# A four-layer graph-attention kernel: the query term moves into the shift row, the isolation count goes, and the small work between the layers is reordered

## The diff under test

- The fp32r row of a tile now holds one value, the shift less 0.2 times the query term; the columns carry the query term times 0.8, so that `nshift` is max(0.2 best, shift). The rows of high and low parts, `query_rows`, `rows_high`, `row_low`, `heads_rows_low`, their DMAs and their waits go.
- The count (16 matmuls and one comparison) goes; a row without neighbours is told from its maximum (`alone`), and its replacement is the sum of the values, spread by four matmuls and scaled on POOL.
- The roots of the variances are taken on ACT (Ln, then Exp of -0.5 times it) in place of POOL's add and power, but for the halves of the first two layers that POOL still takes.
- ELU is Exp on ACT and two DVE operations (max and add, then min and add), where it was Exp and Relu on ACT and two on DVE.
- All 8 maxima of a half of the queries' first key half are taken ahead of the first tile (before: 4), so `MAX_FIRST` takes 4 pieces where it took 8.
- The diagonal's version for layer 2 is written into `mask_t` itself and put back for layer 3, so every tile has one mask matmul.
- On ACT the first ELU of layer 3's input stands ahead of layer 2's last exponential. On PE the turn of that half follows layer 2's loop, and layer 3's rows of the second half (`heads_rows(1)`) stand behind the first shift. Layer 3 turns back two tiles later.

```diff
...
         sp.wait_ge(s_ev["hrow"], ev("hrow", 3, c))
-        for kind in range(3):
-            sp.dma_start(row_d[kind, :, cut(c)], rowp[:, kind, cut(c)].bitcast(F32)).then_inc(s_stored[kind], 16)
+        for kind in range(2):
+            sp.dma_start(row_d[kind, :, cut(c)], rowp[:, kind, cut(c)]).then_inc(s_stored[kind], 16)
...
-            sp.wait_ge(s_stored[kind], 16 * 2)
+        sp.wait_ge(s_stored[1], 16 * 2)
         sp.dma_start(si8[3][n], row_d[1, n:n + 1, :].to_broadcast([P, NODES])).then_inc(s_si8[n], 16)
-        for k, at in enumerate((ROW_HIGH, ROW_LOW)):
...
     def place_shift(n, c):
         sp.wait_ge(s_shift[3], 2 * n + c + 1)
         for it in blocks(c):
-            sp.dma_start(rows_of[3][n][ROW_SHIFT:ROW_SHIFT + 1, it * P:(it + 1) * P].bitcast(F32),
+            sp.dma_start(rows_of[3][n][0:1, it * P:(it + 1) * P].bitcast(F32),
...
-    sp.wait_ge(s_half[2], 2)
     sp.wait_ge(s_zero, 1)
     load_keys(1)
-    for c in range(2):
-        sp.wait_ge(s_ev["hrow2"], ev("hrow2", 3, c))
-        sp.dma_start(row_d[3, :, cut(c)], rowp[:, 3, cut(c)].bitcast(F32)).then_inc(s_stored[3], 16)
     load_rows(1)
     load_keys(2)
     for n in range(1, H):
...
-        pool.tensor_tensor(diag_t[:, j, :], mask_t[:, j, j * P:(j + 1) * P], anti[:, :], ALU.mult).then_inc(s_diag, 1)
+        pool.tensor_copy(diag_t[:, j, :], mask_t[:, j, j * P:(j + 1) * P]).then_inc(s_diag, 1)
+    for j in range(BLOCKS):
+        pool.wait_ge(s_diag, j + 1)
+        own = mask_t[:, j, j * P:(j + 1) * P]
+        pool.tensor_tensor(own, own, anti[:, :], ALU.mult).then_inc(s_loops, 1)
     power(2, "", 0)
-    power(2, "", 1)
...
+    for j in range(BLOCKS):
+        pool.wait_ge(s_score[2], BLOCKS * (j // IB) + j + 1)
+        pool.tensor_copy(mask_t[:, j, j * P:(j + 1) * P], diag_t[:, j, :]).then_inc(s_unlooped, 1)
+    pool.wait_ge(s_vtot, 1)
     for c in range(2):
-        power(3, "", c)
-    pool.wait_ge(s_spare, 2)
+        pool.wait_ge(s_alone, c + 1)
+        for it in blocks(c):
+            pool.tensor_scalar(spare[:, it, :], vtot[:, :], alone[:, it:it + 1], None, ALU.mult).then_inc(s_spare, 1)
+    pool.wait_ge(s_spare, BLOCKS)
...
-        act.activation(by_half(neg, c), by_half(cs, c), ACT.Exp).then_inc(s_ev["ex"], 1)
-        act.wait_ge(s_ev["ex"], ev("ex", stage, c))
-        act.activation(by_half(neg, c), by_half(neg, c), ACT.Relu, scale=-1.0, bias=unit[:, 0:1]
-                       ).then_inc(s_ev["e"], 1)
+        act.activation(by_half(neg, c), by_half(cs, c), ACT.Exp).then_inc(s_ev["e"], 1)
...
+    def root(stage, name, c):
+        k = 0 if name else 1
+        r = rstd[:, k, c * IB:(c + 1) * IB]
+        act.wait_ge(s_ev["var" + name], ev("var" + name, stage, c))
+        act.activation(r, mv[:, k, c * IB:(c + 1) * IB, 1], ACT.Ln, bias=eps[:, 0:1]).then_inc(s_logs, 1)
+        logs_taken[0] += 1
+        act.wait_ge(s_logs, logs_taken[0])
+        act.activation(r, r, ACT.Exp, scale=-0.5).then_inc(s_ev["rstd" + name], 1)
...
+    act.wait_ge(s_eps, 1)
     for e in range(8):
         head_high(1, e)
+        if e == ROOTS1[0]:
+            root(1, "0", 1)
+        if e == ROOTS1[1]:
+            root(1, "", 1)
     turned(1, 1)
...
-    rows_high(2, 0)
+    root(2, "", 1)
     keep_values(2, 0)
     turned(2, 1)
...
-        place_shift(layer, 0)
+            if s == 0:
+                place_shift(layer, 0)
+        if layer == 3:
+            heads_rows(1)
         act.wait_ge(s_open[layer], bent(layer, RING - 1))
         for s in range(total):
+            if layer == 2 and s == ELU3:
+                below_zero(3, 0)
             exps(s)
             r = s - 1 + RING
             if r < total and by_act(layer, r):
                 relu(r)
-            if s == ROWS_AT:
-                rows_high(layer, 1)
             if s == VALUES_AT:
                 keep_values(layer, 1)
             if s == QUERIES_AT:
                 spread_queries(layer, 1)
             if s == PLACE_AT:
                 place_shift(layer, 1)
-            if layer == 3 and s - 1 - FALLBACK_AT in (0, 1):
-                keep_spare(s - 1 - FALLBACK_AT)
+            if layer == 3 and s == FALLBACK_AT + 1:
+                keep_vtot()
...
     heads(2)
-    below_zero(3, 0)
+    root(3, "", 0)
     turned(3, 0)
     below_zero(3, 1)
     spread_queries(3, 0)
-    rows_high(3, 0)
+    root(3, "", 1)
     keep_values(3, 0)
     heads_rows(0)
     turned(3, 1)
-    heads_rows(1)
     heads(3)
     for c in range(2):
         below_zero(4, c)
+        root(4, "", c)
...
-        for name in ("row2", "si", "v") + (("vsum",) if layer == 3 else ()):
+        for name in ("si", "v") + (("vsum",) if layer == 3 else ()):
             pe.wait_ge(s_ev[name], ev(name, layer, 0))
         pe.wait_ge(s_ev["col"], ev("col", layer, 1))
         for bank in range(RING):
             if bank == RING - 1:
                 place_shift(layer, 0)
+                if layer == 3:
+                    heads_rows(1)
                 pe.wait_ge(s_placed[layer], 1)
...
         def add_mask(bank, j, c, opens):
-            if layer == 3 or j // IB != c:
-                pe.matmul(bank, ident_b[:, :], mask_t[:, j, cut(c)], start=opens, stop=False, skip_group_check=True)
-                return
-            at = j % IB * P
-            for a, b, src in ((0, at, mask_t[:, j, c * HALF:c * HALF + at]), (at, at + P, diag_t[:, j, :]),
-                              (at + P, HALF, mask_t[:, j, c * HALF + at + P:(c + 1) * HALF])):
-                if a < b:
-                    pe.matmul(bank[:, a:b], ident_b[:, :], src, start=opens, stop=False, skip_group_check=True)
-                    opens = False
+            pe.matmul(bank, ident_b[:, :], mask_t[:, j, cut(c)], start=opens, stop=False, skip_group_check=True)
         def scores(s):
             n, tt = s // TILES, s % TILES
             c, j, r = tt // BLOCKS, tt % BLOCKS, s % RING
             if j == 0 and n == 0:
-                pe.wait_ge(s_ev["row2"], ev("row2", layer, c))
                 pe.wait_ge(s_placed[layer], c + 1)
             elif j == 0:
-                pe.wait_ge(s_rows[n], 16 * 2)
                 pe.wait_ge(s_place[n][c], 16 * IB)
...
-        def fall_back(c):
-            pe.wait_ge(s_empty, 1)
+        def sum_values():
             pe.wait_ge(s_ev["vsum"], ev("vsum", 3, 1))
-            pe.wait_ge(s_placed[3], 2)
-            for k, it in enumerate(blocks(c)):
-                mm = pe.matmul(ps[:, 5 - c, k * P:(k + 1) * P], empty[:, it * P:(it + 1) * P], vsum[:, :],
-                               start=True, stop=True, skip_group_check=True)
-            mm.then_inc(s_spare_ps, 1)
+            for r in range(H):
+                mm = pe.matmul(ps[D * r:D * r + D, 5, 0:F], ones_f[:, :], vsum[:, :], start=True, stop=True,
+                               skip_group_check=True)
+            mm.then_inc(s_vtot_ps, 1)
         for s in range(total + lag):
             if s < total:
                 scores(s)
-            if s == ROWS_AT:
+            if s == VALUES_AT:
                 if layer == 3:
-                    pe.wait_ge(s_ev["hrow2"], ev("hrow2", 3, 0))
-                query_rows(layer, 1)
-            if s == VALUES_AT:
-                if layer == 3:
-                    pe.wait_ge(s_ev["hrow2"], ev("hrow2", 3, 1))
+                    pe.wait_ge(s_ev["hrow"], ev("hrow", 3, 1))
                 values(layer, 1)
             if s == QUERIES_AT:
-                pe.wait_ge(s_ev["row2"], ev("row2", layer, 1))
                 spread_term(layer, 1, 0, "si")
             if s == PLACE_AT:
                 place_shift(layer, 1)
...
             if layer == 2 and e >= 0:
                 weigh(e)
             if layer == 3:
-                if s - FALLBACK_AT in (0, 1):
-                    fall_back(s - FALLBACK_AT)
+                if s == FALLBACK_AT:
+                    sum_values()
                 if e >= 0 and e % 2 == 1:
                     weigh_pair(e - 1)
-                if e >= BLOCKS and e % BLOCKS == 1:
+                if e >= BLOCKS and e % BLOCKS == 3:
                     turn_back((e - BLOCKS) // TILES, (e - BLOCKS) % TILES // BLOCKS)
-            if layer == 2 and s == total + lag - 2:
-                turn_x(3, 0)
         if layer == 3:
             turn_back(H - 1, 1)
     pe.wait_ge(s_mask2, BLOCKS)
-    pe.wait_ge(s_diag, BLOCKS)
+    pe.wait_ge(s_loops, BLOCKS)
     pe.wait_ge(s_setup, 3)
+    pe.wait_ge(s_sel, 3)
     pe.wait_ge(s_fold, 3)
     heads(2)
+    turn_x(3, 0)
     pe.wait_ge(s_exp[2], TILES)
     spread_term(3, 0, 1, "keys")
     spread_term(3, 0, 0, "si")
-    query_rows(3, 0)
     term_columns(3, 0)
     values(3, 0)
     heads_rows(0)
-    pe.wait_ge(s_half[2], 2)
-    for c in range(2):
-        for j in range(BLOCKS):
-            mm = pe.matmul(ps[:, 4 + c, :], ones_b[:, :], mask_t[:, j, cut(c)], start=j == 0, stop=j == BLOCKS - 1)
-    mm.then_inc(s_cnt, 1)
     pe.wait_ge(s_ev["si"], ev("si", 3, 0))
     turn_x(3, 1)
```

(82 more changed lines are left out.)

43 lines of the change are left out of this document (10 added, 33 removed).

## The program it belongs to

```python
x = layernorm(x + L0(x, adj))   # 4 heads, clipped scores, projections, own layernorm with gamma and beta
x = layernorm(x + L1(x, adj))   # 4 heads, masked softmax attention, projections
x = layernorm(x + L2(x, adj))
x = layernorm(x + L3(x, adj))

def L2(h):                                    # one head of width 128
    Wh = h @ W
    e = leaky_relu((Wh @ a1)[:, None] + (Wh @ a2)[None, :], 0.2)
    att = softmax(where(adj > 0 or i == j, e, -inf))
    return elu(att @ Wh)

def L3(x):                                    # four heads of width 32
    Wh = x @ W[h]
    e = leaky_relu((Wh @ a1[h])[:, None] + (Wh @ a2[h])[None, :], 0.2)
    att = softmax(where(adj > 0, e, -9e15))   # a row without neighbours: the mean of all rows of Wh
    return elu(concat_over_heads(att @ Wh))
```

## Where the time went without the edit

| what | before |
|---|---|
| time, median of 3 runs | 392.17 us (390.62 to 392.93) |
| the profiled execution's own time | 391.51 us |
| its span, slowest core (core 0) | 389.7 us (the 8 cores: 381.6 to 389.7) |
| mean granted TensorE clock, 8 cores | 0.927 to 0.937 |
| PE busy | 311.0 us (80%) |
| DVE busy | 291.8 us (75%) |
| ACT busy | 231.7 us (59%) |
| POOL busy | 115.2 us (30%) |
| chain that ended last | PE 48%, DVE 30%, issue 9%, ACT 6%, DMA 4% |

### One profiled run, no edit

One profiled execution on the slowest core, in us unless ns is written; L12 is line 12 of the kernel. 1 busy time (PEld: TensorE's weight loads), 2 busy tenths in 40 slices (PEclk: granted clock), 3 DMA queues, 4 the chain that ended last, 5 costly groups with the idle time before them and its releaser, 6 DMA issues.

```text
span 389.7 us, 6127 instructions; the slowest of 8 cores (381.6 to 389.7 us)
## 1 busy us (share of the span) xinstructions
PE 311.0 (80%) x2162; PEld 155.8 (40%) x2162; DVE 291.8 (75%) x653; ACT 231.7 (59%) x367; POOL 115.2 (30%) x105
## 2 busy tenths in 40 slices
PE   1187899897883779999989766996978799989960
PEld 0023122222231156777867542794432333333320
DVE  0099989999779569999897656345797978786566
ACT  1043489786752448888676215761468759786640
POOL 8311012322545999999500200001100000001103
PEclk9999699998997799999999957998999989999995
DMA  6997000000002900000000000000013030100001
GB/s 121 190 182 116 1 0 3 0 2 1 3 0 28 188 2 3 2 1 3 0 2 3 3 0 0 2 3 0 5 62 110 1 110 2 55 0 3 0 0 54
DMA packets 11065, 12.23 MB, mean 31 GB/s; under 512 B 4438, under 2 KB 6870, under 8 KB 11036
## 3 DMA queue, kind: packets, MB, share of 16 engines
q0 software_dynamic: 3456, 6.29, 10.3%
q1 hardware_dynamic: 7580, 5.56, 5.4%
HBM read 17.47 MB, written 0.66 MB: 47 GB/s over the span
## 4 chain that ended last, share of the span: by engine, by line
PE 48%; DVE 30%; issue 9%; ACT 6%; DMA 4%; POOL 1%; SPq 0%; POOLq 0%; DVEq 0%; ACTq 0%
PE ps L913 6%; PE ps L1055 5%; DMA arena<-in_brow 4%; DVE vf L1249 4%; PE ps L903 4%; DVE arena L1325 4%; PE ps L923 4%; PE ps L999 3%; PE ps L1024 3%; DVE ks L1191 3%; PE ps L799 3%; PE ps L821 3%; PE ps L830 2%; DVE arena L1409 2%; PE ps L1066 2%
## 5 line engine op out<-in xcount | busy, mean ns | idle before, releaser
L678 ACT ACTIVATE arena<-mask_n,cols 128x512 f32<-128x512 f32 x38 | 27.2, 721 | 27.7 <-DVE mask_n L1495 27.6
L799 PE MATMUL ps<-xT,wts 128*32 128x512 f32 x224 | 35.5, 669 | 7.8 <-DVE ks L1191 3.1
L1409 DVE CUSTOM_DVE_ANT_0 arena<-ps,mask_n 128x1024 f32<-128x1024 f32 x32 | 39.0, 1218 | 3.5 <-PE ps L903 3.3
L647 ACT ACTIVATE arena<-arena,shmx 128x1024 f32<-128x1024 f32 x32 | 36.8, 1149 | 6.1 <-DVE shmx L1409 5.3
L1325 DVE SCALAR_TENSOR_TENSOR arena<-ps,mask_t 128x1024 f32<-128x1024 f32 x32 | 38.2, 1216 | 0.1
L585 ACT ACTIVATE arena<-arena 128x1024 f32<-128x1024 f32 x32 | 32.2, 1046 | 7.6 <-DVE arena L1325 7.6
L454 POOL TENSOR_SCALAR rstd<-mv 128x4 f32<-128x4 f32 x10 | 3.1, 308 | 111.9 <-DVE mv L1273 111.9
L913 PE MATMUL ps<-ident,arena 128*128 128x128 f32 x256 | 33.7, 274 | 0.3 <-ACT arena L624 0.3
L1055 PE MATMUL ps<-arena,v 128*33 128x512 f32 x128 | 33.9, 613 | 0.0
L465 POOL TENSOR_TENSOR cT<-cT,arena 128x512 f32<-128x512 f32 x14 | 17.9, 1278 | 53.4 <-DVE arena L1339 53.4
L913 PEld LDWEIGHTS ps<-ident,arena 128*128 128x128 f32 x256 | 29.3, 140 | 5.8 <-issue 2.1
(11 more groups left out here) (152 smaller groups left out, 638.6 us busy)
## 6 DMA issues: line engine op xcount, KB each, us to landing
mask_t<-in_adj_t POOLq DMA_DIRECT2D x16, 256.0 KB, 10.0
adj_n<-in_adj_n POOLq DMA_DIRECT2D x8, 256.0 KB, 20.9
qs<-row_d SPq DMA_DIRECT2D x3, 512.0 KB, 4.6
ks<-row_d SPq DMA_DIRECT2D x3, 512.0 KB, 3.8
x<-in_x SPq DMA_DIRECT2D x2, 256.0 KB, 8.8
out<-x SPq DMA_DIRECT2D x2, 256.0 KB, 2.3
wts<-in_wts SPq DMA_DIRECT2D x1, 448.0 KB, 20.8
arena<-in_brow SPq DMA_DIRECT2D x1, 256.0 KB, 16.9
```

The lines of the kernel that those rows point to most:

```text
L647: act.activation(prob1[:, n % RING1, :], prob1[:, n % RING1, :], ACT.Exp, scale=-1.0, bias=shmx[:, n % 4:n % 4 + 1], accum_out=den[:, n:n ...
L678: act.activation(prob[:, r, :], src, ACT.Exp, bias=bias).then_inc(s_exp[layer], 1)
L799: mm = pe.matmul(ps[D * r:D * r + D, head_bank(stage, e), :], wts[:, weights(stage, name), D * h:D * h + D], xT[:, cut(c)], start=True, st ...
L1409: dve.tensor_tensor_reduce(prob1[:, n % RING1, :], pf[:, 2 * (n % 2) * HALF:(2 * (n % 2) + 2) * HALF], mask_n[:, i, :], 1.0, -LEAST, ALU.a ...
```

## Measured

Change in run time: -3.6%.

The changed kernel takes 378.01 us (median of 4 runs) against 392.24 us for the kernel before (4 runs): the ratio is 0.964, 95% interval 0.960 to 0.968. Runs in which the cores of one die ran more slowly are left out of all ratios told here. Run once more, unaltered, beside the kernel before, it took 378.91 us against 390.56 us: 0.972, 0.968 to 0.975. Expected of this repeat was 0.973 if some 3 us of the first comparison were a late start of one core in the runs of the kernel before, and 0.964 if all of it was the change; it speaks for the first. The two comparisons give a gain of 14.2 and 11.7 us.

A forecast was written before the change was run, and what follows sets the result against it. The prediction took short hand-over steps between engines, not a busy engine, as the bound where the change acts. Gains of 11 to 13 us, less charges of 1.5 and 1 us, left about 9.5 us: 382.7 us, range 378.5 to 387.5.

The forecast's parts named there:

- the long loops keep nearly all their matmuls: Layers' long loops: almost no matmuls go there; the change acts at short steps handing over between engines.
- First tiles of layer 2: Layer 2's entry: query rows (1.85 us), the 2.86 us wait, four maxima and split diagonal go; gain 4 to 5 us.
- About 1 us before layer 2's first tile: Ahead of layer 2's first tile: maxima fill VectorE's wait for TensorE, root drops two POOL steps; gain about 1 us.
- The turn from layer 2 to layer 3: Between layers: count's 3.63 us and comparison's 1.22 us leave the path, layer 2 ends sooner, maxima added; gain 4 to 5 us.
- about 2 us: End of layer 2: earlier ELU and root let TensorE finish the layer sooner by about 2 us.
- The first tiles of layer 3: Layer 3's entry: a gain of 1 to 1.5 us, before the charges for clock and late store.
- Both charges: Around layer 3's entry: TensorE's granted clock falling from 0.93 towards 0.79, 1.5 us; VectorE waiting for head 1's keys, 1 us.
- the 1 us charged for it: Layer 3: head rows stored later, behind the first shift, so VectorE may wait for head 1's keys; 1 us lost.
- 0.5 us each for the roots of layer 1 and for the end: Layer 1 and the kernel's end: the changed roots give about 0.5 us at each place.

## Review

### Why the prediction was right in direction and too small

Forecast were 382.7 us (378.5 to 387.5) and a gain of 9.5 us; measured were 378.0 us beside 392.2 us and, in a repeat, 378.9 us beside 390.6 us. The direction was right; the first time lies 0.5 us below the range, the repeat inside it. Stretch lengths below are medians over the eight cores. The gains that the forecast listed add up to 11 to 13.5 us, where it said 11 to 13.

**The main cause of the outcome** is that the query term's own rows went, with their matmuls and the waits on them. With these rows put back alone the kernel took 387.0 us, 8 to 9 us more than the changed kernel; from the last context of layer 1 to the end the cores took 7.8 us more, of which 4.3 to 4.8 us lie between layer 2's first shift and its first value matmul. In the kernel before, the rows cost less than that: there that last stretch took 13.2 us, with them put back alone 14.8. TensorE's clock was low behind their wait on three of eight cores there, and on all eight with them put back. Next come the steps between the layers (roots on ScalarE, the shorter ELU, its earlier place): put back together they make it 384.4 us and 4.8 us longer. Third is the later turn back in layer 3: with it two tiles earlier the kernel took 382.8 us, and layer 3's value matmuls 77.1 us where they take 74.4. These three overlap: together (7.8, 4.8 and 3.3 us from that context to the end) they are more than the 11.3 us by which the changed kernel is shorter there (169.2 to 157.9 us; 158.5 in the repeat). It was both work and waiting: in this part TensorE is busy for 7.6 us less and idle for 3.1 us less.

**The step that failed: "the long loops keep nearly all their matmuls", with no term for layer 3's loop.** The matmuls did stay, but for 1.7 us of those that replace rows without neighbours, and the loop is 2.6 us shorter (77.06 to 74.45 us). The diff named the turn back two tiles later, and the waits of the kernel before had the reason: at that matmul TensorE waited 5.0 us in all for VectorE's copy of the accumulator, 2.3 us of it at once, and behind that one wait its granted clock was 0.59 for 4 us. The prediction names neither the wait nor the clock behind it. With the early turn back put back alone, the loop takes 77.06 us again (75.7 to 78.9 over the cores), with 5.1 us of the same wait and again a clock of 0.59 behind it. This missing term is more than the 0.5 us by which the range was missed.

**First tiles of layer 2: 4 to 5 us forecast, 2.7 to 3.2 us measured** (from the first shift to the first value matmul 13.2, and after the change 10.0 and in the repeat 10.5). The mechanism was right, the size too high for the median core, as the terms counted (1.85 us of query rows, 2.86 us of wait, maxima and split mask) included two that are worth next to nothing there: with the mask split again layer 2's value matmuls took 20.3 us instead of 20.2, and with the four maxima back in the first tiles the way from the shift to the first value matmul took 10.6 us. On three cores it went from 16.0 us to at most 10.6, as there the clock fell behind the wait; the mean over the cores, 3.8 to 4.1 us, is near the forecast.

**About 1 us before layer 2's first tile: 1.2 us measured**, all from the root (6.4 to 5.2 us with the root on ScalarE); the maxima in VectorE's wait moved the first shift by nothing (8.0 and 8.0 us).

**The turn from layer 2 to layer 3: 4 to 5 us forecast, 4.6 to 4.8 us measured, which is luck.** The forecast gave the count most of it: 3.63 us of matmuls and 1.22 us of comparison on the path. But the way from layer 2's last value matmul to layer 3's first shift fell only from 17.3 to 16.8 us (17.1 in the repeat), and with the roots, the ELU and the order as before, but without the count and the query rows, it took 16.2 us: their removal was worth 1.1 us there. In the kernel before about 3 us of the count were on VectorE's path (its comparison waited 1.8 to 2.1 us for the matmuls), but two other chains now end just as late: VectorE takes four more maxima of 0.6 us each ahead of the shift, and without the count TensorE's keys and columns run at the lower clock, 1.7 us longer. With the four maxima moved back the way from the second normalised half to the shift took 7.7 us, as in the changed kernel (7.5 and 7.7), so the second chain alone is enough. With the count put back alone 1.0 to 1.2 us return; there TensorE would wait 3.54 us for the normalised half, and the matmuls fit into that wait. The larger part of the gain is layer 2's value matmuls, 24.4 to 20.2 us, where the forecast gave "about 2 us" to the earlier ELU and root: with these and the order back they take 24.6 us and the way to the first shift 0.6 to 0.9 us less, some 3.6 us together. A chain of releases shows what ended last in that execution; a term in it is not yet what its removal gives, as the next wait may stand right behind it.

**The first tiles of layer 3: 1 to 1.5 us of gain forecast and 2.5 us charged against it, so 1 to 1.5 us more; 0.5 us more measured** (11.4 to 11.9). Both charges show in the traces. The granted clock from the first shift to the first value matmul was 1.00 before and 0.76 to 0.94 after, and the stretch took 13.1 us on the cores at 0.76 and 11.8 to 11.9 us on the others; the transposes of the first shift took 1.86 us where they took 1.03. The keys of head 1 came later, and VectorE waited 0.6 to 3.3 us for them; where the clock was up, layer 3's loop took 74.2 us on the cores that waited up to 2.2 us and 74.6 to 74.9 us on those that waited 2.5 to 3.0 us, so less than the 1 us charged for it. Of TensorE's clock the Trainium skill says, in "TensorE: Matmul & The Clock Gate", Part 1, that it stands at 1.2 GHz when the engine has been idle and at 2.4 GHz when it has been busy. The trace agrees: 1.86 and 1.03 us for the same eight transposes, 2.07 and 1.12 us for the same two matmuls of the keys.

**0.5 us each for the roots of layer 1 and for the end: 0 measured** (up to the last context of layer 1, counted from the first clip, 181.9 us before, 182.2 and 183.1 us after; the end 11.4 and 11.4 us). At the end, ScalarE's root of the first half now stands ahead of the second half's exponential.

**The other 3 us, between the 11.3 us of the stretches and the 14.2 us of the first comparison's medians,** stay open. In the two profiled executions the slowest cores' spans differ by 13.9 us, and 4.6 us of this lie ahead of layer 0's first clip, which the slowest core began at 35.2 us before the change (5.3 us behind the median core) and at 30.6 us after it; the repeat gave 11.7 us. That such a late start stood in the other runs of the first comparison too is not shown, since only profiled executions tell when a core started. A part may still be the change: on the three cores whose clock fell behind the query rows' wait, the part from layer 1's last context to the end shrank from 172 to at most 159.5 us, by 12.4 us or more, and the time is that of the slowest core. The forecast's sum knew neither term.

### What to carry to other kernels

Where short steps hand over between engines, price a step by the wait that stands behind it and by what that wait does to TensorE's clock, not by its duration: 16 matmuls of 3.63 us and their comparison, put back, cost 0.6 us, because the next input came no sooner, and two ScalarE steps of 0.5 us in place of two on POOL, with one ELU step less and an earlier place, were worth nearly 5 us. Read every move in a diff, even of two tiles in a loop, against the waits at exactly that instruction: layer 3's turn back had 5.0 us of them, one long enough to lower the clock. And compare two kernels by stretches, for the time of the slowest core holds its late start as well; take the median over the cores, and then look at each core, as the median hid the three on which the first tiles of layer 2 took 16 us and not 13.

### What the runs showed of the hardware

- A single wait of a little over 2 us can bring TensorE back to its lower clock, but it doesn't always. With the query rows back, a tile's two matmuls took 0.38 and 0.59 us before a wait of 2.25 us and 0.63 and 0.99 us after it, and the second of the two took 0.99 us on all eight cores. In layer 3's loop the clock fell behind a wait of 2.3 us on all eight cores of the kernel before; with the early turn put back alone, it fell behind 2.4 us on seven cores and stayed at 1.00 on one. In the kernel before, a wait of 2.86 us for the low part of the query rows left the upper clock on five cores and the lower on three. The same two matmuls behind it took 1.13 us on core 0 and, on core 1:

```profile
238.11 2.07 PE L757 MATMUL ps<-xT,aaw 128*128 128x512 f32 x2 [2.86 <-DVE rowst L1204]
```

- So the stretch with that wait, from layer 2's first shift to its first value matmul, had two lengths in one execution of the kernel before: 12.9 to 13.4 us on five cores and 15.9 to 16.1 us on the three whose clock was down behind the wait. In the changed kernel all cores lie between 9.6 and 10.6 us. The Trainium skill ("TensorE: Matmul & The Clock Gate", "HAM oscillation — how this bites in real kernels") tells of a kernel whose TensorE falls back to the lower clock at every recurring wait; these runs show it at single waits between stages.
- Matmuls in a wait can pay for a part of themselves: the count raised the granted clock of the turn from 0.80 to 0.92, and the keys and columns behind it took 1.7 us less (2.07 to 1.12 and 1.71 to 0.95).
- On four values per partition POOL took 0.23 and 1.04 us (add, then power), ScalarE 0.30 and 0.21 us (logarithm, then exponential). The Trainium skill, "GPSIMD Engine Reference", section 3.1, gives as one reason for slow instructions of this engine two software steps of dispatch per instruction; the 0.23 us of the add show that it isn't dispatch alone that makes the power slow.
